# Two-layer tower: beta in later tiles, relus ahead of squares, earlier scaling in the first expert stage

### What does this kernel compute?

```python
logits = xf @ Wg
topv, topi = jax.lax.top_k(logits, 2)
gate_w = jax.nn.softmax(topv, axis=-1)
h = relu(einsum('td,edh->teh', xf, W1) + b1)
y = einsum('teh,ehd->ted', h, W2) + b2
mu, var = mean(y, -1), mean((y - mu) ** 2, -1)
y = (y - mu) / sqrt(var + EPS) * gamma + beta
out = sum(gate_w[:, :, None] * take_along_axis(y, topi[:, :, None], axis=1), axis=1)
```

### Which lines change?

Four edits. On TensorE the combine transposes go from tile 1 to tile 3, and the beta products of groups 0 and 1 to tile 4, of groups 2 and 3 to tile 7. On VectorE beta is added to two groups behind the sum of tiles 2 and 3, and to the other two behind that of tiles 6 and 7. On ScalarE the relus of the next group stand ahead of the squares of a tile, and the copies of `combT` behind the squares of tile 3. The four scalings of the next tiles stand behind experts 0, 1, 2, 3 instead of 0, 2, 4, 5. (`w_b2`'s call of `weighted_rows` passes all groups, as before.)

```diff
             for i in I:
                 g, j = i // GT, i % GT
-                if i == 1:
+                if g + 1 < NG:
+                    hidden0(g + 1, 2 * j)
+                    hidden0(g + 1, 2 * j + 1)
+                squares(i)
+                if i == 3:
                     for c in G:
                         src = tr.full(act, ("combT0", c))
                         nc.scalar.copy(combT[0:E0, c * GC:(c + 1) * GC], src[0:E0, :]).then_inc(tr.emptied, 1)
-                squares(i)
-                if g + 1 < NG:
-                    hidden0(g + 1, 2 * j)
-                    hidden0(g + 1, 2 * j + 1)
...
-            take_after = (0, 2, 4, 5)
+            take_after = (0, 1, 2, 3)
...
-            for g in G:
-                s = slice(g * GT, (g + 1) * GT)
-                src = tr.full(dve, ("beta0", g)).rearrange("p (i f) -> p i f", i=GT)
-                nc.vector.tensor_tensor(h[:, s, :], src, h[:, s, :], ALU.add).then_inc(tr.emptied, 1)
-            tr.taken(dve, ("beta0", NG - 1))
+            def add_beta(groups):
+                for g in groups:
+                    s = slice(g * GT, (g + 1) * GT)
+                    src = tr.full(dve, ("beta0", g)).rearrange("p (i f) -> p i f", i=GT)
+                    nc.vector.tensor_tensor(h[:, s, :], src, h[:, s, :], ALU.add).then_inc(tr.emptied, 1)
+                tr.taken(dve, ("beta0", groups[-1]))
+
             for i in range(0, NT, 2):
                 add_tiles(i)
+                if i == 2:
+                    add_beta((0, 1))
+                if i == 6:
+                    add_beta((2, 3))
...
-            def weighted_rows(queue, key, ckey, n, w):
+            def weighted_rows(queue, key, ckey, n, w, groups):
 
                 tr.taken(pe, (ckey, NG - 1))
-                for g in G:
-                    tr.taken(pe, (ckey, g))
+                for g in groups:
                     dst = queue.fill(pe, (key, g))
...
-                    if g * GT + j == 1:
+                    if g * GT + j == 3:
                         combine_transposed("combT0", E0, comb0_ready)
-                        weighted_rows(tr, "beta0", "combT0", E0, w_beta)
+                    if g * GT + j == 4:
+                        weighted_rows(tr, "beta0", "combT0", E0, w_beta, (0, 1))
+                    if g * GT + j == 7:
+                        weighted_rows(tr, "beta0", "combT0", E0, w_beta, (2, 3))
```

More of the change, by code:

```diff
@@ L1667, in _ @@
             combine_transposed("combT1", ES, comb1_ready)
-            weighted_rows(tm, "b2", "combT1", ES, w_b2)
+            weighted_rows(tm, "b2", "combT1", ES, w_b2, G)
             pe.wait_ge(tr.emptied, len(tr.at))
```

### What does the profiler show before the change?

One profiled execution on the slowest core, in us unless ns is written; L12 is line 12 of the kernel. 1 busy time (PEld: TensorE's weight loads), 2 busy tenths in 40 slices (PEclk: granted clock), 3 DMA queues, 4 the chain that ended last, 5 costly groups with the idle time before them and its releaser, 6 DMA issues.

```text
span 559.2 us, 10170 instructions
## 1 busy us (share of the span) xinstructions
PE 470.7 (84%) x2884; PEld 361.2 (65%) x2884; DVE 330.8 (59%) x1119; ACT 279.9 (50%) x892; POOL 182.0 (33%) x188
## 2 busy tenths in 40 slices
PE   5679996898979877657998999979999999999900
PEld 3434433566648655645656586669999999999800
DVE  1792667668626879997179955024555555555406
ACT  4442976643555668532114773315556556656500
POOL 6620000000000000002100006777777777777740
PEclk9969997799977989965995999988999999999965
DMA  6560000000000000384000202222122222111137
GB/s 205 150 212 0 1 0 1 1 1 0 2 0 1 1 2 0 115 370 192 2 0 2 84 2 49 59 58 60 55 59 56 55 58 54 57 54 55 53 114 294
DMA packets 11713, 35.44 MB, mean 63 GB/s; under 512 B 4721, under 2 KB 5451, under 8 KB 11147
## 3 DMA queue, kind: packets, MB, share of 16 engines
q1 hardware_dynamic: 5451, 20.23, 9.7%
q0 software_dynamic: 6208, 14.55, 9.3%
HBM read 27.36 MB, written 7.41 MB: 62 GB/s over the span
## 4 chain that ended last, share of the span: by engine, by line
PE 61%; DVE 17%; ACT 8%; POOL 5%; issue 4%; DMA 3%; SPq 0%; DVEq 0%; POOLq 0%
PE pst L1292 47%; PE pst L1643 4%; POOL sb_work L460 3%; DVE sb_bn L783 2%; PE pst L1466 2%; ACT sb_sq L655 2%; PE pst L1535 2%; POOL ys L496 2%; DVE sb_x_row L797 2%; DVE sb_early L1060 2%; DMA sb_late<-ys 2%; DVE sb_h L1081 2%; PE pst L1677 1%; ACT sb_work L645 1%; DVE sb_late L1081 1%
## 5 line engine op out<-in xcount | busy, mean ns | idle before, releaser
L760 ACT ACTIVATE sb_sq<-pst,sb_b1T 128x128 f32<-128x128 f32 x316 | 90.1, 368 | 68.9 <-PE pst L1292 68.9
L1292 PE MATMUL pst<-sb_xT,sb_zc 128*128 128x128 f32 x632 | 85.5, 279 | 1.9 <-DVE sb_xT L1263 1.9
L1292 PE MATMUL pst<-sb_work,sb_sq 128*128 x632 | 83.8, 276 | 0.4 <-ACT sb_sq L760 0.4
L487 POOL DMA_INDIRECT sb_area<-rows,sb_row_list x56 | 54.7, 976 | 86.8 <-DVE sb_row_list L1225 70.0
L1292 PEld LDWEIGHTS pst<-sb_xT,sb_zc 128*128 128x128 f32 x632 | 78.2, 195 | 3.1 <-issue 2.3
L1292 PEld LDWEIGHTS pst<-sb_work,sb_sq 128*128 128x128 f32 x632 | 76.9, 192 | 0.7 <-issue 0.6
L475 POOL TENSOR_TENSOR sb_h<-sb_h,sb_row 128x512 f32<-128x512 f32 x4 | 5.0, 1262 | 219.2 <-DVE sb_x_row L797 219.2
L1292 PE MATMUL pst<-sb_xT,sb_w_e 128*128 128x512 f32 x128 | 65.9, 643 | 5.2 <-ACT sb_work L645 4.6
L496 POOL DMA_INDIRECT ys<-sb_area,sb_dest_list x56 | 54.6, 975 | 17.1 <-issue 9.8
L1261 DVE COPY sb_zc<-sb_early 128x512 f32 x79 | 34.9, 442 | 36.5 <-issue 29.6
L655 ACT ACTIVATE sb_sq<-pst 128x128 f32<-128x128 f32 x128 | 33.4, 280 | 24.3 <-DVE sb_early L1060 24.3
(11 more groups left out here) (284 smaller groups left out, 818.0 us busy)
## 6 DMA issues: line engine op xcount, KB each, us to landing
sb_work<-in_ffn_w SPq DMA_DIRECT2D x1, 4096.0 KB, 14.3
sb_early<-in_ffn_w SPq DMA_DIRECT2D x1, 4096.0 KB, 12.4
sb_late<-ys SPq DMA_DIRECT2D x4, 512.0 KB, 6.7
sb_row<-in_rows SPq DMA_DIRECT2D x1, 1216.0 KB, 7.7
rows<-sb_x_row SPq DMA_DIRECT2D x1, 1152.0 KB, 4.2
sb_w_e<-in_moe_w SPq DMA_DIRECT2D x2, 512.0 KB
sb_w_e<-in_ffn_w SPq DMA_DIRECT2D x2, 512.0 KB, 3.9
sb_xT<-ys SPq DMA_DIRECT2D x2, 512.0 KB, 7.9
```

Source lines behind the costliest of these rows:

```text
L487: pool.indirect_dma_start(out=xin(n), out_offset=None, in_=rows_dram[0:T, :], in_offset=bass.IndirectOffsetOnAxis(ap=row_list[:, n:n + 1], ...
L760: ins = nc.scalar.activation(hT[:, n % 2, f, :], bank[4 + n % 2][:, f * P:(f + 1) * P], ACT.Gelu, bias=b1T[:, bass.ds(e * FC + f, 1)])
L1292: return nc.tensor.matmul(out_, lhsT, rhs, start=start, stop=stop)
```

### What were the times without the change?

| | |
|---|---|
| median of 3 runs | 556.64 us |
| the profiled execution | 561.13 us |
| its span | 559.2 us |
| TensorE busy in the span | 470.7 us (84%) |
| VectorE | 330.8 us (59%) |
| ScalarE | 279.9 us (50%) |
| GpSimd | 182.0 us (33%) |

### What happened to the run time?

The kernel now needs 1.2% less time.

The changed kernel takes 550.74 us (median of 4 runs, 549.07 to 554.56); the kernel before, run beside it, 559.12 us (556.52 to 561.67). The ratio is 0.9876, with a 95% interval of 0.9828 to 0.9925: about 6.9 us faster (4.2 to 9.6); the medians themselves lie 8.4 us apart. The profiled execution took 550.82 us, its span 548.9 us, against 561.13 and 559.2.

What follows compares the result with a forecast made beforehand. The prediction took VectorE's weighted sums in the first layer's expert stage to set the time. Its terms, 11 - 5 - 2.5 + 3 = 6.5 us, took 556.6 to 550.0 us, range 545.5 to 555.5.

Steps and rivals of the forecast that it cites:

- The start of the first sum, 11 us uncovered: First layer's expert stage: with beta later, VectorE's first sum can start at 162.2 instead of 173.23; 11 us won.
- The wait at tile 4, 5 us given back: At tile 4 TensorE waits for ScalarE's copies, its clock falls, tile 5's outputs wait behind 16 beta products; 5 us lost.
- Beta's adds between sums, 2.5 us: On VectorE the four adds of beta stand between sums, no longer in a wait; 2.5 us lost.
- What the relus and the earlier scalings bring, 3 us: At two group borders, outputs wait less for relus and ScalarE gets more time; VectorE wins 3 us.
- The strongest way to a slower kernel: Wait at tile 4 grows to 10 us, nothing comes back: 558.7 us, 562 with another stall; slower by over 1% 0.07.

### Why was the prediction right in the time, and where its account of it was off?

The prediction was 550.0 us, from a sum of 11 - 5 - 2.5 + 3 = 6.5 us: the first sum of weighted expert outputs starts earlier, a wait at tile 4 and beta's adds give part back, and relus and scalings bring 3. Measured were 550.74 us and a ratio of 0.9876 (0.9828 to 0.9925), 6.9 us of 559.12. The stretch from the last step of the combine weights to the end of the sums, on VectorE, fell from 92.7 to 83.7 us in the two traces, by 9.0 us. That the time came so near to the sum was in part luck: beta's move brought less than the sum gives it and the relus more, the two misses partly cancel, and the interval of the time (4.2 to 9.6 us) holds the sum's 6.5 as well as the stretch's 9.0.

**The main cause.** The relus ahead of the squares. On ScalarE, a relu of the next group's hidden rows stood behind eight squares and a root (2.3 us), and in tile 0 also behind a table load (1.28 us). TensorE's next hidden products wait for that relu to empty a bank, and TensorE runs its program in order, so the outputs and, at the start, all beta products waited too. With the relus' place changed and nothing else, the kernel took 551.82 us, a ratio of 0.9879 beside 0.9876 for the whole change, and the stretch 85.9 us: 6.8 of 9.0 us. With all of the change but the relus, it took 558.14 us, a ratio of 0.9995 (0.9944 to 1.0047).

**The start of the first sum, 11 us uncovered: right in size.** It starts 8.4 us behind the last combine step instead of 19.4. With beta moved alone the 11.0 us appear too, and 8.7 of them are lost again: 557.10 us, 2.3 us off the stretch where the sum gives beta 11 - 5 - 2.5 = 3.5, and a ratio whose interval (0.994 to 1.0014) holds 1. And part of the late start was not beta's doing: with the relus moved and beta left in tile 1, beta's products began 8.3 us behind the step instead of 12.9.

**The wait at tile 4, 5 us given back: right, its make-up not.** The second sum took 14.3 us instead of 9.1. The prediction put it down to the copies, the falling clock and the 16 beta products, 2.9 us. With the copies of the transposed weights ahead of the squares of tile 3, those products unmoved, the sum took 8.2 us and the kernel 547.49 us, and VectorE waited 1.05 us for the outputs behind the products. The larger part is the wait of TensorE for the copies (3.2 us in the changed kernel, behind the squares of tile 3) and the clock that fell behind it, 0.83 from 170 to 180 us instead of 1.00.

**Beta's adds between sums, 2.5 us: right.** Two pairs, 1.3 us each.

**What the relus and the earlier scalings bring, 3 us: the step that missed.** It was mis-sized. Between the kernel with beta moved alone and the whole change the stretch fell by 6.6 us (90.3 to 83.7) and the median by 6.4 (557.10 to 550.74). Of the 6.6 us, 3.2 are in the fourth sum and 1.1 in the sixth, where the borders between groups of four tiles are; 1.4 are in the first and 0.9 in the second sum, which the prediction did not count. The term was set by the borders alone, and it left out that the same wait stands in tile 1 before the first sum: in the kernel before, TensorE's hidden products waited 2.66 us there for a relu and then ran at half clock, 3.78 us for four. The other half of the step, that earlier scalings give ScalarE more time, fell: with the scalings put back to where they were, the changed kernel took 551.13 us and its stretch was 0.5 us shorter, not longer.

**The strongest way to a slower kernel.** It needed a wait of 10 us at tile 4 and nothing won behind it; the second sum lost 5.2, and the later sums won. Its 558.7 us do not follow from its terms either: 556.6 - 11 + 10 + 2.5 is 558.1.

What stays open is whether beta's move adds anything once the relus are ahead. Relus alone and the whole change have ratios of 0.9879 (0.9802 to 0.9955) and 0.9876. The stretches say 85.9 us without and 83.2 with beta moved, both with the scalings as before; but in the trace of relus alone the 32 beta products took 7.09 us at a fallen clock, and 4.88 in that of relus and scalings, where the code ahead of them is the same, so 2.2 of those 2.7 us can be scatter.

The Trainium skill, page "Perfetto Trace Analysis", section Optimization Strategy, says to find the gaps on the engine in question, then the semaphore and the instruction that would release it, and to make that one start sooner or finish faster. Here the traces agree: the instructions that freed TensorE were relus of 0.69 us each, and moving them up took 6.8 us off the stretch with no work taken away.

### What carries over to other kernels?

Where an engine feeds two others, try first in its queue the short instruction that the busiest of them waits for, and behind it the long run of work whose result is wanted later; here that was a change of order and nothing else, and took the kernel to 551.82 us. Before a block of work is moved out of the way, look at why it is late: 4.6 us of the late start of beta's products were their own engine's wait for a relu and the half clock behind it. And a moved block brings its own hand-overs along: its copies, put behind another run of squares, cost 4 us in the new place.

### What did the runs show of the hardware?

The granted clock followed short waits in the middle of busy work. In the kernel before, TensorE waited 2.66 us from 156.7 us on, and was at 0.50 of its clock (1.2 of 2.4 GHz) from 160 to 165 us, where the same four products took 3.78 us instead of 1.88. In the changed kernel a wait of 3.23 us, at 166 us, was followed by 0.66 from 170 to 175 us. The clock also fell without so long a wait: with the relus moved and beta in tile 1, TensorE waited 1.15 and 0.66 us around the second half of the transposes, and was at 0.50 from 160 to 165 us while it ran beta's products without a gap; with the scalings moved as well it came to 0.50 only from 165 to 170 us, behind the same waits. Whether the waits or the beta products themselves brought it down is not shown. The window of the kernel before, from 160 to 165 us, with the granted clock as the third number from the end:

```profile
160.00:165.00 5.00, 5.00 (x14) 1.97 (x13) 0.00 (x0) 0.73 (x2) 0.00 (x0) 0.50 0.00 0
```

The Trainium skill, page "TensorE: Matmul & The Clock Gate", Part 1, says that the slow level is the default and that activity releases it; the traces agree, with 0.50 behind the wait and 1.00 in steady work (180 to 190 us of the changed kernel).

The scatter was larger than some of the effects: the runs of the one kernel of before spread over 553.17 to 562.46 us, and the last combine step came between 150.9 and 153.9 us in the traces used, whose code ahead of it is the same. A stretch between two marks takes the latter out, but not the clock's share, which was 2.2 us between two traces of the same beta products.
